# Four attention rows instead of two under a token scatter, and the adding up moved behind the last row

## The chip, the cores and the metric

The kernel runs on one core of one Trainium2 chip. The metric is the device time of one execution in microseconds. The kernel before was timed in three runs, and the median counts.

## The reference

Four transformer layers follow one another on x of shape (16, 256, 128), float32. Each layer normalises x and adds an attention branch and a feed-forward branch to it:

```python
xn = _layernorm(x)
x = x + _L0_attn_ref(xn, ...) + _L0_ffn_ref(xn, ...)   # and so for layers 1 to 3
```

The change concerns layer 0. Its attention has 16 heads of 8 dimensions, rotary embedding and a full softmax over the 256 tokens of one batch row. Its feed-forward is a mixture of 8 experts (128 to 512 to 128, ReLU): each of the 4096 tokens goes to its two most probable experts, each expert keeps at most 1280 tokens (those with the largest gates), and the results are added, weighted by the gates. Layer 1 is a linear recurrence with a dense 15-expert mixture, layer 2 has attention and a top-1 mixture, layer 3 attention with a causal mask and a gated feed-forward.

## The kernel before

x stays in on-chip memory (X, 32 tiles of 128 tokens). A layer begins with `phase_a`: POOL works out the inverse deviations, VectorE (DVE) normalises X into XN, TensorE (PE) transposes, ScalarE (ACT) copies to XT, and the router's logits are made. Then come the turns, `run_turns`: turns -2 to 16, one batch row per turn. In turn n the engines work on several rows at once, as `turn_steps` lists it for all of them: row n+2 is projected (P, heads 6 and 7 of 16), split by POOL into half-precision parts (one addition at line 1008, a cast at 1016, a subtraction at 1018), written to memory by SP (K, line 1597) and read back spread over the partitions by ACT's queue (line 931); row n+1 has its values (V), row scores (S) and row maxima (M); row n has its key scores and exponentials (T; line 894 on ACT) and its weighted sums (O); row n-1 is transposed, divided and added to X (J, line 1513). Turns -2, -1 and 16 do a part of this. Turns inside `LOOPS[layer]` run as a hardware loop of two turns, the others are written out.

Layer 0's mixture works on sorted tokens. In turn -2 `routing` chooses experts and works out each token's place. POOL then scatters the normalised tokens, one indirect DMA for 128 tokens and one of the two choices, 64 in all (`scatter`, line 1058). `SCATTERS` says how many in which turn; in a turn they are spread over the steps S (turn -1) or D (from turn 0; one D per head), in POOL's program order, and POOL does not wait for other engines at a D. Ahead of the 33rd POOL waits for the first 32 and copies new home numbers into XN's last column (line 1057).

72 blocks of 128 sorted tokens follow, six a turn in `BLOCK_TURNS`. Each is a transpose (X), eight matmuls of the block's expert (H: four; Y: four) and a copy to ysb (line 1434); POOL sends the result home, token by token, with an indirect DMA (`send_home`, line 948). SP loads the first six experts' weights at the end of turn -1, and the first six token blocks at the end of the turn ahead of the first block turn, behind a wait for all 64 scatters; later ones are loaded as places come free. In a turn without blocks, PE runs one more matmul per head that nothing uses (`keep_clock`, line 623).

Which tokens an expert keeps is searched bit by bit on DVE and PE (C and c), three steps a turn in `SEARCH_TURNS`; `CAPACITY_TURN` holds the last steps (u, U).

Then the results come home. SP waits for all of `send_home` and issues 16 loads of 256 KB (`load_homes`, line 1584; eight chunks of four tiles, first choice to XN, second to XT) at the start of the turn in `HOME_LOADS`. DVE adds them to X tile by tile (`combine`: two multiply-adds at line 1299, statistics at 1304 and 1307). Layer 1 takes only half of its tokens through `phase_a` ahead of its turns, so layer 0 adds 18 tiles and layer 1's turns the other 14. Before the change these 18 are spread over the D steps from turn 14, head 6, on (`COMBINE_FROM`, `combined_at`).

Of the kernel before, what the change touches and what calls it, by code (L numbers as in the profile page):

```python
# [25 lines left out]
B = 16  # L26
T = 256
NT = B * T // P
# [28 lines left out]
SORTED = (0, 2)  # L57
# [6 lines left out]
HOMES = 1 + max(TOPK[l] for l in SORTED) * NT * P  # L64
ZEROED_BLOCKS = 24
BLOCKS_A_TURN = {0: 6, 2: 3}
BLOCK_TURNS = {0: range(2, 14), 2: range(1, 14)}
SCATTERS = {0: {-2: 8, -1: 18, 0: 19, 1: 19}, 2: {-2: 6, -1: 13, 0: 13}}
SEARCH_STEPS, SEARCHES_A_TURN, MARKS_A_SEARCH = 5, 3, 6
SEARCH_TURNS = range(2, 12)  # L70
CAPACITY_TURN = 12

COMBINE_FROM = {0: (14, 6), 2: (14, 6)}
HOME_LOADS = {0: {14: range(0, 8)}, 2: {14: range(0, 8)}}
HOMES_A_LOAD = 4
GROUPS = NT // 4

# [2 lines left out]
EARLY = {0: GROUPS, 1: 4, 2: GROUPS, 3: 8}  # L80
ADDED = {l: min(4 * EARLY[l + 1] + 2, 2 * (B - 2)) for l in SORTED}
# [9 lines left out]
def blocks_of(layer, n):  # L91

    if layer not in SORTED or n not in BLOCK_TURNS[layer]:
        return 0, 0
    first = BLOCKS_A_TURN[layer] * (n - BLOCK_TURNS[layer][0])
    return first, max(0, min(BLOCKS_A_TURN[layer], BLOCKS[layer] - first))
# [26 lines left out]
LAG = 3  # L123
S_BANKS = {0: 2, 1: 2, 2: 2, 3: 3}
Y_BANKS = {0: 1, 1: 2, 2: 1, 3: 1}
LOOPS = {0: (2, 12), 1: (6, 14), 2: (2, 14), 3: (2, 14)}
PROJECT_AT, VALUES_AT = 6, 8
MAXIMA_AT = (10, 2)
PACK_AT, SPREAD_AT = 9, (12, 15)
# [2 lines left out]
def turn_steps(layer, n):  # L132
# [24 lines left out]
    else:  # L157
        frame = []
        for h in range(H):
# [14 lines left out]
            if ahead and h == MAXIMA_AT[0]:  # L174
                frame += [("M", 0)]
            if layer == 0 and n in SEARCH_TURNS and h < SEARCHES_A_TURN * SEARCH_STEPS:

                k, part = divmod(h, SEARCH_STEPS)
                frame += [("c", 10 * k + part) if part else ("C", k)]
            if layer == 0 and n == CAPACITY_TURN:  # L180
                frame += {2: [("u", 0)], 5: [("U", 0)], 8: [("U", 1), ("U", 2)]}.get(h, [])
# [53 lines left out]
def run_turns(eng, layer, body, unlooped=0, behind_first=None):  # L235

    last = B + 1
    loop_from, loop_to = LOOPS[layer][0], LOOPS[layer][1] - unlooped
    for n in range(-2, loop_from):
        body(Turn(layer, n))  # L240
        if n == -2 and behind_first is not None:
            behind_first()
    with eng.Fori(0, (loop_to - loop_from) // 2) as loop:
        for par in range(2):
            body(Turn(layer, loop_from + par, loop))
    for n in range(loop_to, last):
        body(Turn(layer, n))
# [25 lines left out]
class TurnChain(Chain):  # L273


    def __init__(self, eng, sem, layer):
        super().__init__(eng, sem)
        self.total, self.counts = 0, {}
        self.loop_from, self.loop_to = LOOPS[layer]

# [25 lines left out]
def build(nc, d, out):  # L306
    ctx = ExitStack()
    with ctx:
# [8 lines left out]
        def sem(name):  # L317
            if name not in sems:
                sems[name] = ctx.enter_context(nc.semaphore(name))
            return sems[name]  # L320
# [164 lines left out]
        def place_in(turn, i):  # L485
# [3 lines left out]
            ring = IN_FLIGHT[l]  # L489
            first = per * (turn.n - BLOCK_TURNS[l][0]) + i  # L490
            rounds = first // ring + 1
# [10 lines left out]
        def homes_in(l):  # L502
            return 16 * sum(TOPK[m] for m in SORTED if m <= l)
# [13 lines left out]
        def _(pe):  # L517
# [119 lines left out]
            def take_turn(turn):  # L637
# [4 lines left out]
                for at, (kind, k, local) in enumerate(turn.steps):  # L642
# [29 lines left out]
                    elif kind == "C":  # L672
                        first = SEARCHES_A_TURN * SEARCH_TURNS[0] - 1
                        pe.wait_ge(sem("counted"), PRIMED + turn.count(SEARCHES_A_TURN, k - first))
# [269 lines left out]
        def _(pool):  # L944
# [8 lines left out]
            for l in range(4):  # L953
# [40 lines left out]
                def take_turn(turn):  # L994
# [3 lines left out]
                    halves = []  # L998
                    sorts = SCATTERS[l].get(turn.n, 0) if l in SORTED and turn.loop is None else 0
                    for kind, k, local in turn.steps:  # L1000
# [65 lines left out]
        def _(dve):  # L1066
# [220 lines left out]
            def combine(l, final, stats, tiles, gathered=True):  # L1287


                for t in tiles:  # L1290
                    if t < NT and not gathered and t % 8 == 0:
                        dve.wait_ge(sem(f"ld_x{t // 8}"), 16)
                    if t < NT and gathered:
                        dve.wait_ge(sem(f"fetched{t // HOMES_A_LOAD}"), homes_in(l))
                        for choice in range(TOPK[l]):
                            if choice:
                                chain.wait(final[t])
                            src = XN[:, t, 0:P] if choice == 0 else XT[:, t * P:(t + 1) * P]
                            final[t] = chain.mark(dve.scalar_tensor_tensor(
                                X[:, t, :], src, gk[:, choice, t:t + 1], X[:, t, :], ALU.mult, ALU.add))  # L1300
                    if 1 <= t <= NT:
                        if gathered:
                            chain.wait(final[t - 1])
                        stats[t - 1] = chain.mark(dve.bn_stats(st6[:, (t - 1) % 4, :], X[:, t - 1, :]))
                    if t >= 2:
                        chain.wait(stats[t - 2])
                        last = chain.mark(dve.bn_aggr(MV[:, t - 2, :], st6[:, (t - 2) % 4, :]))
                        if (t - 2) % 4 == 3:
                            chain.wait(last)
                            dve.sem_inc(sem("stats"), 1)  # L1310

            def combined_at(l, n, h):
                in_turns = ADDED[l]
                first_n, first_h = COMBINE_FROM[l]
                steps, at = H * (B - first_n) - first_h, H * (n - first_n) + h - first_h
                return range(in_turns * at // steps, in_turns * (at + 1) // steps) if at >= 0 else ()
# [13 lines left out]
            def take_turn(turn, tc):  # L1330
                l, par, nxt = turn.layer, turn.par, 1 - turn.par
# [8 lines left out]
                def before_x(c=None):  # L1340
                    m = last_x[2 if c is None else c]
                    if m is not None:
                        tc.wait(m)
# [16 lines left out]
                for kind, k, local in turn.steps:  # L1360
# [39 lines left out]
                        if k == 1:  # L1400
                            dve.sem_inc(s("v_ready"), 1)
                    elif kind == "D":
                        if l in SORTED and turn.loop is None:
                            combine(l, *added[l], combined_at(l, turn.n, k))
                    elif kind == "S":
                        j, col = k // NG, 32 * (k % NG) + MAXROW
# [115 lines left out]
                    elif kind == "E":  # L1522
                        before_x()
                if l == 0 and turn.n == LOOPS[0][0] - 1:
                    tc.pad(SEARCHES_A_TURN * MARKS_A_SEARCH)
                tc.leave()

            added = {l: ({}, {}) for l in SORTED}
            for l in range(4):
                phase_a(l)  # L1530
                if l == 0:
                    dve.wait_ge(sem("ld_cst"), full["ld_cst"])
                if l < 3:
                    dve.wait_ge(sem(f"ld_{l}"), full[f"ld_{l}"])
                    if not AHEAD[l]:
                        choose(l, 0)
                if l == 1:
                    if EARLY[l] == GROUPS:
                        choose(l, 1)
                    chain.link(dve.memset(GA[:, :, 15:16], 1.0))  # L1540
                    dve.sem_inc(sem("gates"), 1)
                    dve.wait_ge(sem("lam_tanh"), 1)
                    chain.link(dve.tensor_scalar(lam1[:, :], lamt[:, :], 0.5, 0.5, ALU.mult, ALU.add))
                    chain.link(dve.tensor_scalar(oml[:, :], lamt[:, :], -0.5, 0.5, ALU.mult, ALU.add))
                    chain.link(dve.tensor_copy(lamrow[:, :], lam1[:, :].to_broadcast([P, T])))
                tc = TurnChain(dve, sem(f"L{l}_dve_chain"), l)
                run_turns(dve, l, lambda turn: take_turn(turn, tc),
                          behind_first=(lambda: routing(l)) if l in SORTED else None)
                dve.wait_ge(sem(f"L{l}_x_final"), PRIMED + B)
                if l == 1:  # L1550
                    row_stats(chain, NT - 2)
                    dve.sem_inc(sem("stats"), GROUPS - AHEAD[2])
                if l in SORTED and EARLY[l + 1] == GROUPS:
                    combine(l, *added[l], range(ADDED[l], NT + 2))

        primed = [n for n in sems if n in SHARED_SIGNALS or (n.startswith("L") and not n.endswith("_chain"))]

# [2 lines left out]
        def _(sp):  # L1560
# [55 lines left out]
            def sp_turn(turn):  # L1616
# [3 lines left out]
                ring, per = IN_FLIGHT.get(l, 0), BLOCKS_A_TURN.get(l, 0)  # L1620
                if l in SORTED and turn.loop is None and turn.n in HOME_LOADS[l]:
                    load_homes(l, HOME_LOADS[l][turn.n])
                for kind, k, local in turn.steps:
# [4 lines left out]
                    elif kind == "Y" and l in SORTED:  # L1628
                        first = per * BLOCK_TURNS[l][0]
                        place_ = place_in(turn, k)[0]  # L1630
# [9 lines left out]
                if l in SORTED and turn.n == -1:  # L1640
                    sp.wait_ge(sem("places_ready"), 1 + SORTED.index(l))
                    for k in range(ring):
                        load_weights(l, k, k)
                if l in SORTED and turn.n == BLOCK_TURNS[l][0] - 1:
                    sp.wait_ge(sem("sorted_out"), 16 * NT * sum(TOPK[m] for m in SORTED if m <= l))
# [130 lines left out]
```

## Time and profile before

| | us |
|---|---|
| median of three runs | 1787.87 |
| lowest, highest run | 1781.26, 1794.38 |
| the profiled execution's own time | 1792.37 |
| its span, first to last instruction | 1790.1 |
| PE busy | 1502.5 (84%) |
| DVE busy | 1148.8 (64%) |
| ACT busy | 868.7 (49%) |
| POOL busy | 446.7 (25%) |

The times are shares of one execution; layer 0 with its turns takes about the first third of the span. A busy share is a mean over stages with different limits, so the stages have to be looked at one by one: the rows further down cut layer 0 at the first exponential of each turn. An engine's idle time is put down to the instruction or DMA that ended it; "issue" means that nothing in the profile ended it, "remote" that the releaser is not in the profile.

### The profile page before, as it was taken

How to read it: one execution, taken by the hardware profiler on the slowest of the kernel's cores; microseconds unless marked ns; L12 is line 12 of the kernel's file. 1: busy time of each engine (PE TensorE's matmuls, PEld its weight loads, DVE VectorE, ACT ScalarE, POOL GpSimd, SP SyncE). 2: the span in 40 equal slices, each digit the busy share in tenths (PEclk: the TensorE clock that was granted, in tenths of full speed). 3: DMA queues.
4: the chain of work that ended last, by engine and by line, in shares of the span. 5: the costliest groups of instructions: out<-in, count | busy, mean ns of one | idle time of the engine just before them, and what ended most of it. 6: DMA issues, size and time to landing. Idle time of an engine off the chain costs nothing.

```text
span 1790.1 us, 40935 instructions
## 1 busy us (share of the span) xinstructions
PE 1502.5 (84%) x11707; PEld 944.5 (53%) x11707; DVE 1148.8 (64%) x3266; ACT 868.7 (49%) x1971; POOL 446.7 (25%) x542
## 2 busy tenths in 40 slices
PE   5345799999998969999995688899889699999998
PEld 4112566656665447878884244455554355555554
DVE  6733566666666847666665456566668567777774
ACT  1012344444444524434441145566666168888886
POOL 3465223223223112322222632122223100000000
PEclk9997799999999969999995589899999679999998
DMA  8331344544543422232320233344442111111110
GB/s 263 125 133 57 105 152 130 169 139 138 158 139 99 122 95 95 96 130 107 141 95 21 98 103 111 102 137 138 138 138 76 30 42 52 52 47 48 51 47 10
DMA packets 127879, 184.82 MB, mean 103 GB/s; under 512 B 14656, under 2 KB 107216, under 8 KB 125344
## 3 DMA queue, kind: packets, MB, share of 16 engines
q1 hardware_dynamic: 94864, 144.54, 25.2%
q10 hardware_dynamic: 26112, 25.17, 4.8%
q0 software_dynamic: 6816, 14.02, 2.2%
q8 instruction: 45, 0.74, 0.2%
q14 instruction: 42, 0.34, 0.1%
HBM read 148.44 MB, written 42.84 MB: 107 GB/s over the span
## 4 chain that ended last, share of the span: by engine, by line
PE 58%; DVE 19%; issue 11%; ACT 4%; DMA 3%; POOL 2%; another core or an unknown queue 1%; DVEq 1%; SPq 0%; ACTq 0%; POOLq 0%
PE pO L777 8%; PE pT_ L634 6%; PE pH L568 6%; PE pH L660 6%; PE pY L668 5%; PE pY L581 5%; DVE mx L1411 4%; PE pS L720 3%; PE pS L742 3%; ACT pex L894 2%; PE pT_ L632 2%; PE pT_ L534 2%; DMA stk<-packed_qk 1%; DVE ob L1507 1%; PE pY L589 1%
## 5 line engine op out<-in xcount | busy, mean ns | idle before, releaser
L894 ACT ACTIVATE pex<-pT_ 128x512 f32<-128x512 f32 (+1 forms) x768 | 427.6, 561 | 486.0 <-PE pT_ L634 262.2
L1411 DVE TENSOR_REDUCE mx<-pS 128x2 f32<-128x512 f32 x512 | 347.8, 689 | 158.3 <-PE pS L611 89.3
L634 PE MATMUL pT_<-stk 32*128 32x256 f16 x1024 | 201.3, 282 | 92.5 <-DVE mx L1411 33.3
L948 POOL DMA_INDIRECT home_y<-ysb,home x117 | 115.4, 987 | 543.3 <-DVE ysb L1434 281.6
L611 PE MATMUL pS<-stk 32*128 32x256 f16 x1024 | 207.6, 291 | 28.5 <-DVEq L1154 17.6
L777 PE MATMUL pO<-pex,va 128*9 128x256 f32 (+1 forms) x3072 | 203.9, 386 | 2.7 <-ACT pex L894 2.7
L634 PEld LDWEIGHTS pT_<-stk 32*128 32x128 f16 x1024 | 55.4, 93 | 208.7 <-issue 86.3
L887 ACT ACTIVATE wb<-pH,b 128x256 f32<-128x256 f32 x256 | 107.6, 471 | 112.6 <-PE pH L568 112.2
L581 PE MATMUL pY<-wb,w 128*128 128x256 f32 x512 | 130.9, 392 | 11.0 <-DVE wb L1450 11.0
L568 PE MATMUL pH<-XT,w 128*128 128x256 f32 (+1 forms) x512 | 133.1, 388 | 1.1
L660 PE MATMUL pH<-xsT,wb 128*128 128x128 f32 x888 | 133.3, 295 | 0.3 <-ACT xsT L863 0.3
L898 ACT ACTIVATE pT_<-later 128x384 f32<-128x384 f32 x256 | 126.9, 496 | 8.1
L668 PE MATMUL pY<-wb,hbs 128*128 128x128 f32 x888 | 128.5, 288 | 1.5 <-DVE ysb L1436 0.2
L660 PEld LDWEIGHTS pH<-xsT,wb 128*128 128x128 f32 x888 | 113.1, 199 | 22.3 <-issue 20.4
L1418 DVE SCALAR_TENSOR_TENSOR stk<-pS,stk 128x512 f16<-128x512 f32 x94 | 65.0, 691 | 88.4 <-PE pS L742 70.7
L668 PEld LDWEIGHTS pY<-wb,hbs 128*128 128x128 f32 x888 | 107.4, 191 | 25.8 <-issue 21.1
L923 ACT ACTIVATE xts<-pO 128x256 f32<-128x256 f32 x192 | 73.0, 380 | 91.7 <-PE pO L777 79.2
L581 PEld LDWEIGHTS pY<-wb,w 128*128 128x128 f32 x512 | 96.6, 194 | 32.0 <-DVE wb L1450 14.8
L777 PEld LDWEIGHTS pO<-pex,va 128*9 128x9 f32 x3072 | 67.2, 92 | 82.8 <-issue 33.6
L1058 POOL DMA_INDIRECT sorted_x<-XN,slot x96 | 93.3, 972 | 69.6 <-DVEq L1195 32.1
L1016 POOL CAST qk<-qkf 128x512 f16<-128x512 f32 x48 | 29.7, 618 | 316.4 <-DVE qkf L1387 298.4
L568 PEld LDWEIGHTS pH<-XT,w 128*128 128x128 f32 x512 | 96.5, 193 | 19.9 <-ACT wb L887 7.5
(226 smaller groups left out, 2584.6 us busy)
## 6 DMA issues: line engine op xcount, KB each, us to landing
wb<-in_w SPq DMA_DIRECT2D x72, 514.0 KB
stk<-packed_qk ACTq DMA_DIRECT2D x96, 256.0 KB, 2.7
wb<-in_w SPq DMA_DIRECT2D x39, 578.0 KB
packed_qk<-qk SPq DMA_DIRECT2D x144, 128.0 KB, 2.0
wb<-gates_turned SPq DMA_DIRECT2D x8, 2048.0 KB, 7.1
pex<-gates_turned SPq DMA_DIRECT2D x8, 2048.0 KB, 7.1
xsb<-sorted_x SPq DMA_DIRECT2D x111, 64.5 KB, 3.9
sorted_x<-in_c_places SPq DMA_DIRECT2D x4, 1548.0 KB, 15.5
```

What stands on the lines that cost most here:

```text
L568: ins = pe.matmul(bank[:, half * T:(half + 1) * T], w, XT[:, bass.ts(turn.row(), T)], start=True, stop=True)
L581: ins = pe.matmul(pY[:, 0:T], w2[1][:, 2 * m + half, :], hb[:, m % 4, half * T:(half + 1) * T], start=False, stop=2 * m + half == 15)
L611: return pe.matmul(bank[:, part * T:(part + 1) * T], stk[rows, side, j, part * P:(part + 1) * P], stk[rows, side, j, T:2 * T], start=True, ...
L634: return pe.matmul(bank[:, part * T:(part + 1) * T], key, stk[rows, side, j, 0:T], start=True, stop=True)
L660: ins = pe.matmul(pH[:, local % 2, f * P:(f + 1) * P], wb[:, place_, f * P:(f + 1) * P], xsT[:, ring, :], start=True, stop=True)
L668: ins = pe.matmul(pY[:, 0:P], hbs[:, ring, f * P:(f + 1) * P], wb[:, place_, FF + f * P:FF + (f + 1) * P], start=(f == 0), stop=(f == NF - 1))
L777: ins = pe.matmul(pO[32 * g:32 * g + DH + 1, q0:T], va[:, par ^ back, kc, h, :], pex[:, h % 8, kc * T:kc * T + T - q0], start=(kc == 0), s ...
L887: ins = act.activation(hb[:, k % 4, half * T:(half + 1) * T], bank[:, half * T:(half + 1) * T], ACT.Relu, bias=b1[1][:, 2 * k + half:2 * k ...
L894: ins = act.activation(pex[:, k % 8, 0:n], bank[:, 0:n], ACT.Exp)
L898: ins = act.activation(bank[:, 0:n], later[:, :], ACT.Copy)
L948: pool.indirect_dma_start(YH, bass.IndirectOffsetOnAxis(ap=home[:, place_:place_ + 1], axis=0), ysb[:, place_, :], None).then_inc(sem(f"ho ...
L1411: ins = dve.tensor_reduce(mx[:, :, j, col], bank.rearrange("p (c n) -> p c n", c=2), AX.X, ALU.max)
```

## The change

The constants of layer 0 move: 64 scatters are spread over turns -2 to 3 instead of -2 to 1, the blocks run in turns 4 to 15 instead of 2 to 13, the search in turns 4 to 13 instead of 2 to 11, the capacity steps in turn 14 instead of 12, and the hardware loop covers turns 4 to 13 instead of 2 to 11. Layer 0 drops out of `COMBINE_FROM`: no tile is added in its turns, the home loads are issued at the start of turn 16, and `combine` runs for tiles 0 to 17 behind all turns. Layer 2 is as before.

```diff
-BLOCK_TURNS = {0: range(2, 14), 2: range(1, 14)}
-SCATTERS = {0: {-2: 8, -1: 18, 0: 19, 1: 19}, 2: {-2: 6, -1: 13, 0: 13}}
+BLOCK_TURNS = {0: range(4, 16), 2: range(1, 14)}
+SCATTERS = {0: {-2: 8, -1: 12, 0: 11, 1: 11, 2: 11, 3: 11}, 2: {-2: 6, -1: 13, 0: 13}}
 SEARCH_STEPS, SEARCHES_A_TURN, MARKS_A_SEARCH = 5, 3, 6
-SEARCH_TURNS = range(2, 12)
-CAPACITY_TURN = 12
-
-COMBINE_FROM = {0: (14, 6), 2: (14, 6)}
-HOME_LOADS = {0: {14: range(0, 8)}, 2: {14: range(0, 8)}}
+SEARCH_TURNS = range(4, 14)
+CAPACITY_TURN = 14
+
+COMBINE_FROM = {2: (14, 6)}
+HOME_LOADS = {0: {B: range(0, 8)}, 2: {14: range(0, 8)}}
...
-LOOPS = {0: (2, 12), 1: (6, 14), 2: (2, 14), 3: (2, 14)}
+LOOPS = {0: (4, 14), 1: (6, 14), 2: (2, 14), 3: (2, 14)}
...
                     elif kind == "D":
-                        if l in SORTED and turn.loop is None:
+                        if l in COMBINE_FROM and turn.loop is None:
                             combine(l, *added[l], combined_at(l, turn.n, k))
...
-                if l in SORTED and EARLY[l + 1] == GROUPS:
-                    combine(l, *added[l], range(ADDED[l], NT + 2))
+                if l in SORTED:
+                    combine(l, *added[l], range(ADDED[l] if l in COMBINE_FROM else 0,
+                                                NT + 2 if EARLY[l + 1] == GROUPS else ADDED[l]))
```

## Rows read from the trace of the kernel before

**Rows 1.** The page's first line.

```profile
span 1790.1 us, 40935 instructions
```

**Rows 2.** Busy time by stretch: layer 0's turns 0-3, 12-15, seam; layer 2's turn 0.

```profile
core 0: us, PE busy (x) PEld busy (x) DVE busy (x) ACT busy (x) POOL busy (x), PEclk, DMA share, GB/s
106.90:138.90 32.00, 22.60 (x149) 7.93 (x149) 14.19 (x25) 10.42 (x20) 18.22 (x20) 0.95 0.25 82
138.90:180.90 42.00, 24.08 (x171) 8.94 (x170) 15.73 (x30) 10.74 (x20) 22.17 (x24) 0.70 0.18 53
180.90:223.10 42.20, 34.21 (x265) 22.43 (x266) 21.62 (x62) 15.30 (x33) 10.33 (x11) 0.81 0.35 101
223.10:256.50 33.40, 30.88 (x266) 20.43 (x267) 21.94 (x63) 15.06 (x33) 9.39 (x10) 0.95 0.49 149
522.80:560.90 38.10, 31.68 (x265) 20.32 (x266) 25.34 (x67) 14.96 (x32) 9.33 (x10) 0.91 0.42 128
560.90:590.00 29.10, 28.40 (x260) 18.87 (x260) 17.91 (x42) 14.96 (x32) 9.36 (x10) 1.00 0.27 89
590.00:610.10 20.10, 17.45 (x165) 6.65 (x163) 17.60 (x44) 11.15 (x21) 1.36 (x2) 1.00 0.83 225
610.10:626.00 15.90, 15.16 (x121) 5.56 (x121) 13.78 (x57) 11.06 (x20) 4.34 (x8) 1.00 0.01 3
626.00:630.50 4.50, 2.12 (x24) 1.20 (x24) 1.55 (x6) 0.38 (x1) 0.75 (x1) 1.00 0.00 0
1010.70:1041.20 30.50, 24.15 (x144) 7.78 (x143) 13.67 (x23) 10.45 (x19) 14.87 (x16) 0.61 0.25 81
```

**Rows 3.** Timeline of POOL in turn -1: start, length, instruction, idle time before.

```profile
81.73 0.96 POOL L1058 DMA_INDIRECT sorted_x<-XN,slot  x1 [0.30 <-issue]
...
90.30 1.28 POOL L1008 TENSOR_TENSOR qkf<-qkf 128x512 f32<-128x512 f32 x1
```

**Rows 4.** Line 1058 in layer 0: ns min/median/max, first and last start.

```profile
L1058 POOL DMA_INDIRECT sorted_x<-XN,slot x64: 957/962/1294, 68.4 to 182.4; - x64
```

**Rows 5.** Timelines of POOL, ACT and DVE, turns 0 and 1.

```profile
131.95 0.99 POOL L1058 DMA_INDIRECT sorted_x<-XN,slot  x1 [0.17 <-issue]
...
152.53 0.96 POOL L1058 DMA_INDIRECT sorted_x<-XN,slot  x1 [0.30 <-issue]
...
156.21 0.39 ACT L923 ACTIVATE xts<-pO 128x256 f32<-128x256 f32 x1 [11.46 <-remote]
...
156.27 0.69 DVE L1418 SCALAR_TENSOR_TENSOR stk<-pS,stk 128x512 f16<-128x512 f32 x1 [10.71 <-remote]
```

**Rows 6.** Timelines of POOL and of ACT's queue, turn 1.

```profile
167.70 1.26 POOL L1008 TENSOR_TENSOR qkf<-qkf 128x512 f32<-128x512 f32 x1 [14.22 <-DVE qkf L1377]
...
177.09 0.37 ACTq L931 DMA_DIRECT2D stk<-packed_qk  x1
```

**Rows 7.** Timeline of PE, the first transposes of turn 2.

```profile
186.63 1.00 PE L691 MATMUL pH<-ident,xsb 128*128 128x128 f32 x2 [5.82 <-DMA xsb<-sorted_x]
```

**Rows 8.** Timeline of PE, end of turn 13.

```profile
588.31 1.16 PE L668 MATMUL pY<-wb,hbs 128*128 128x128 f32 x8
...
589.31 0.38 PE L623 MATMUL pT_<-maskb,identb 128*128 128x512 bf16 x1
```

**Rows 9.** Timelines of DVE and of SP's queue, turns 13 and 14.

```profile
589.67 0.28 DVE L1434 COPY ysb<-pY 128x128 f32<-128x128 f32 x1
...
593.12 0.36 SPq L1584 DMA_DIRECT2D XN<-home_y  x1
```

**Rows 10.** DMA issues, 593.4 to 594: count, KB, us from issue to landing.

```profile
XT<-home_y SPq DMA_DIRECT2D x1, 256.0 KB, 3.6
```

**Rows 11.** Timeline of DVE, the last tiles added and layer 1's first normalisations.

```profile
623.35 0.32 DVE L1299 SCALAR_TENSOR_TENSOR X<-XN,gk,X 128x128 f32<-128x128 f32 x1
...
624.26 0.32 DVE L1299 SCALAR_TENSOR_TENSOR X<-XN,gk,X 128x128 f32<-128x128 f32 x1
...
630.47 4.20 DVE L1094 TENSOR_SCALAR XN<-X,MV,rstd 128x128 f32<-128x128 f32 x16 [0.23 <-DVEq L1514]
```

**Rows 12.** DMA queues between 139 and 157 us: packets, MB, share.

```profile
q8 instruction: 1, 0.02, 0.4%
```

## The prediction

> **What bounds the kernel now.** I read the page first, for the span [rows 1], then the busy times by stretch with one stretch per turn of layer 0, then the timeline inside the turns that stand out. The profiled execution took 1792.4 us, 2.3 us more than its span; the median of the runs is 1787.9, so my sum is a difference that I add to the median.
>
> A turn here runs from its first exponential to that of the next one. The reader should look at how far PE's busy time is from each length [rows 2]. Turn 13, with six token blocks, has PE busy 28.4 of 29.1 us: it is bound by PE. Turn 3, the steady kind with blocks and search steps, takes 33.4. The attention-only turns at the front are nothing like that: turn 0 takes 32.0 with PE busy 22.6, turn 1 takes 42.0 with 24.1 and a mean granted clock of 0.70 (so partly at 1.2 instead of 2.4 GHz). Turn 2, the first with blocks, takes 42.2, 8.8 over turn 3. The attention-only turns at the back are short, 20.1 and 15.9, because no further row is projected and packed under them. So the front of layer 0 has slack that is due to the scatter, and the back has the adding up hidden under it. The change touches both.
>
> **Turn -1: a gain.** A scatter occupies POOL for 0.96 us and 0.30 of idle time, 1.26 together. The addition that starts the packing of row 1 stands behind the scatters [rows 3]; with 18 in the turn, 9 run ahead of it, with 12 only 6. Three fewer: 3.8 us. The chain behind that addition (pack, spread, first exponential of turn 0) moves as a whole, so I count all of it.
>
> **Is a scatter dearer under more attention?** All 64 lie between 957 and 1294 ns, median 962 [rows 4], in turns in which DVE is busy and idle alike, so I keep 1.26. The Trainium skill (SBUF — State Buffer, section "Who interferes with whom") says that a DMA issued from GpSimd is held up where VectorE runs operations that lock their shared port; by its figure of about 3.1 us for such a DMA, eleven scatters would take 34 us of POOL in a turn. The row does not show that lengthening, and the row decides.
>
> **Turns 0 and 1 become turns 0 to 3.** Two things lengthen them now.
>
> First, a hold-up. From 131.95 to 152.53 POOL issues 17 scatters with one copy between [rows 5]. In the second half of that burst ScalarE and VectorE wait 11.5 and 10.7 us for a releaser that the profile cannot name, and both go on at 156.2, when the burst has ended. The data that they want (PE's results) are long there. I read it as an effect of a long burst. With eleven per turn the bursts are: six in turn -1 and five in turn 0; then, from turn to turn, five behind the packing and five ahead of the next projection, 10 x 1.26 and a copy, 13 us instead of 21.5. The one into turn 1 is broken, because there the 33rd scatter waits for the first 32 to land. So I take the hold-up in turn 1 as gone and 2 us each in turns 2 and 3.
>
> Second, a chain. In turn 1 the addition runs at 167.70, the spread of the packed rows is issued at 177.09 [rows 6] and turn 2 starts at 180.9: 13.2 us. Two scatters lie inside it, between addition, cast and subtraction; with eleven per turn it is one: 11.9. Ahead of it stands the way from the start of a turn to the addition: 28.8 us in turn 1, of which 10.7 is the hold-up, so at most 18.1, which still has shorter waits of the same kind and the lower clock in it. From below: turn 13 without its blocks, with the clock-keeping matmuls that a turn without blocks has, would be 29.1 - 16.0 + 6.1 = 19.2 (the prices follow below); half of that is 9.6. I take 14.0, so an attention-only turn is 14.0 + 11.9 = 25.9, bounds 21.5 and 30.0. Layer 2 has one such turn, with 13 scatters: 30.5 [rows 2]; it is the nearest row on the high side.
>
> Turn 0 starts with the weight loads still in flight; I take its own 32.0 less one scatter in the chain and 1.2 of hold-up: 29.5. Sum of the four: 29.5 + 25.9 + 2 x 27.9 = 111.2, against 74.0 now: +37.2.
>
> **The first turn with blocks** (2, then 4). PE waits 5.8 us for the first tokens [rows 7], since the last scatters end behind the start of the turn, and 8.8 is lost in all. Behind the addition run ten of a turn's 19 scatters now and six of 11 then: they end four scatters, 5.0 us, earlier, and the turn's start comes 1.3 earlier, so the wait shrinks by 3.8 to about 2. I leave 3.0 of the 8.8 for it and what follows from it: -5.8. The nine turns after it (3 to 11, then 5 to 13) carry the same blocks and search steps: 0.
>
> **The last two turns get the blocks.** A block is a transpose and two groups of eight matmuls of 1.16 us [rows 8], 2.3 us; with the transpose (its first pair, at the low clock, took 1.0 us in [rows 7], so 0.5 at most) 2.7, six of them 16.0. In exchange sixteen clock-keeping matmuls of 0.38 us go, 6.1. Turn 15: 15.9 + 16.0 - 6.1 = 25.8. Turn 14 is filled by VectorE's adding up now; its PE time is 17.5, so 17.5 + 16.0 - 6.1 = 27.4, plus the capacity step, which makes turn 12 9.0 longer than turn 13: 36.4. Together 62.2, where turns 12 and 13 took 67.2: -5.0. The old turns 14 and 15 drop out: -36.0.
>
> **The adding up, now in the open.** Before, its 18 tiles lay under turns 14 and 15, and layer 1's first normalisation started 4.5 us behind turn 15. Now it starts from the last block's result: in turn 13 that copy ran at 589.67 and the first home load was issued at 593.12 [rows 9], 3.4 us later; the second load, issued right behind it at 593.5, landed 3.6 later [rows 10]; so adding starts 7.4 us behind the copy. A tile takes 0.91 us back to back [rows 11], 18 of them 16.4, and the loads (16 on SP's queue) keep ahead of that. With the copy 0.3 ahead of the turn's end and 0.3 for the last step, the normalisation starts 23.8 behind the turn: +19.3. Behind VectorE's wait stand layer 1's normalisations, and PE and ScalarE wait for those; nothing else can fill it. Bounds: 17.5 and 22.9, if the landing takes half or twice as long (no row shows it with the queues as empty as they will be). SP's sixteen issues end ahead of the normalisation, so the queue costs layer 1 nothing.
>
> **Sum.** -3.8 + 37.2 - 5.8 - 5.0 - 36.0 + 19.3 = +5.9 us. Predicted: 1787.9 + 5.9 = 1793.8 us (the profiled execution's own 1792.4 would become 1798.3), no change that can be told (1%, 17.9 us, is about what a measurement of this kernel can tell from none). What the scatter gives back at the front is spent again at the seam to layer 1.
>
> **Rivals.**
> 1. *The hold-up comes back (slower).* If a burst of ten scatters is enough, turns 0 to 3 look like turn 0 now or layer 2's turn 0, about 31.5 each: 126, 14.8 more than my sum: 1808.6. For it: layer 2's turn [rows 2] with 13 scatters. Against: those bursts are longer. It decides from about 31 us per attention-only turn. The same price would come out if the hold-up is not of the burst at all but of program code: between 139 and 157 us the queue that loads instructions has one entry [rows 12], and turns 0 to 3 all stand outside the loop. The Trainium skill (Runtime: NRT & Kernel Launch, section "Instruction fetch mechanics") says that each engine streams its program in blocks and that a taken branch out of the loaded pages stalls it; by that rule shorter bursts would not help. The row has a single packet of 0.02 MB for two engines that go on at the same moment, which speaks against it.
> 2. *No hold-up at all (still no change).* Turn 0 at 27, the others at 24.2: 99.6, 11.6 less: 1782.2. For it: the chain is 11.9 and PE's share of such a turn only 19.2. Against: PE's clock falls while it waits for the spread.
> 3. *The chain is hidden too (faster).* Four turns at PE's 19.2 to 20: 80, 31 less: 1762.6. Against: 11.9 us of packing and spreading behind a projection in mid-turn leave no room for it.
> 4. *The change doesn't do what it says:* the scatters end no earlier against the first blocks, and turn 4 keeps its 5.8 us of waiting: 1799.6, inside my range.
>
> **Chances.** My forecast with rival 4: 0.60; rival 2: 0.14; rival 1: 0.19; rival 3: 0.07. Rival 1 lies partly below the 1% line, my own case partly above it. Faster 0.08, same 0.72, slower 0.20. Range 1776 to 1810: from below rival 2 to just past rival 1.
>
> **What would show it.** After the change turn -1 should be some 4 us shorter; turns 1 to 3 should take 25 to 28 us with no unnamed wait over 4 us in them; PE's wait for the first tokens in turn 4 should be under 3 us; turns 14 and 15 about 36 and 26; and between the last exponential and layer 1's first normalisation PE should be idle some 20 us, with VectorE adding at 0.91 us a tile. An attention-only turn above 30 us, or a seam above 24, would make the forecast wrong on the slow side; turns of 21 us or adding up that overlaps the last turn, on the fast side.

## The result, and the profile after

The kernel after takes 1796.84 us (median of 24 runs, 1789.64 to 1802.61), the kernel before in the same runs 1786.01: 10.8 us more, a ratio of 1.0065 with a 95% interval of 1.0050 to 1.0079. The forecast was 1793.8, no change that can be told at 1%; the rise is clear of the noise of these runs, and under 1%. The profiled execution took 1796.68; it ran the same instructions in a longer span.

```profile
span 1794.4 us, 40935 instructions
```

The busy times by stretch, cut at the same exponentials as [rows 2]: turns 0 to 4, turns 14 and 15, and the stretch from the end of turn 15 to layer 1's first normalisation.

```profile
core 0: us, PE busy (x) PEld busy (x) DVE busy (x) ACT busy (x) POOL busy (x), PEclk, DMA share, GB/s
98.20:128.40 30.20, 23.23 (x153) 7.95 (x153) 14.20 (x25) 10.54 (x20) 14.58 (x16) 0.73 0.39 139
128.40:157.30 28.90, 23.60 (x172) 9.39 (x172) 15.70 (x29) 10.75 (x21) 15.12 (x17) 0.80 0.19 57
157.30:188.70 31.40, 25.03 (x176) 9.67 (x172) 15.59 (x29) 10.87 (x20) 14.11 (x16) 0.77 0.16 46
188.70:219.20 30.50, 24.38 (x170) 9.37 (x166) 15.13 (x29) 10.78 (x20) 12.51 (x14) 0.72 0.17 53
219.20:258.90 39.70, 34.67 (x265) 22.32 (x266) 22.07 (x63) 15.29 (x32) 8.01 (x8) 0.81 0.36 103
552.00:589.30 37.30, 30.87 (x255) 19.82 (x256) 23.87 (x63) 14.98 (x33) 6.18 (x7) 0.86 0.38 115
589.30:613.50 24.20, 24.03 (x206) 16.12 (x207) 4.00 (x17) 14.75 (x32) 5.56 (x6) 1.00 0.20 62
613.50:638.50 25.00, 2.50 (x29) 1.46 (x27) 17.78 (x77) 0.39 (x1) 5.04 (x9) 0.62 0.67 174
```

The reader should see three things. The four attention-only turns take 28.9 to 31.4 us, together 121.0, with PE's clock at a mean of 0.72 to 0.80: shorter than the old turn 1, but none near the 25.9 of the forecast. Turn 15 with its blocks is filled by PE (24.03 of 24.20). And in the last stretch PE is busy for 2.5 us of 25.0.

The stretches of layer 0, side by side (before from [rows 2]; the nine turns from the ends of their neighbours):

| stretch | before | after | measured | forecast |
|---|---|---|---|---|
| up to turn 0 | 106.9 | 98.2 | -8.7 | -3.8 |
| attention-only turns (two, four) | 74.0 | 121.0 | +47.0 | +37.2 |
| first turn with blocks | 42.2 | 39.7 | -2.5 | -5.8 |
| nine turns with blocks and search | 299.7 | 293.1 | -6.6 | 0 |
| last two block turns | 67.2 | 61.5 | -5.7 | -5.0 |
| old turns 14 and 15 | 36.0 | - | -36.0 | -36.0 |
| end of turn 15 to the normalisation | 4.5 | 25.0 | +20.5 | +19.3 |
| sum: start of that normalisation | 630.5 | 638.5 | +8.0 | +5.9 |

Each column is one execution. Experiment 2 has the program of the kernel before in its first two lines, and took 103.3 and 75.9 us there: a few us of a line are variation.

Behind that point the two profiles differ by another -3.7 us. That is variation: over the fourteen profiles of this study the rest of the kernel, which no edit touches, takes 1145 to 1160 us, and the kernel before had the longest.

The timelines of VectorE and of SP's queue behind turn 15: the last block's copy, the first home load, the first tile added, and the normalisation.

```profile
614.06 0.28 DVE L1434 COPY ysb<-pY 128x128 f32<-128x128 f32 x1
...
617.52 0.38 SPq L1585 DMA_DIRECT2D XN<-home_y  x1
...
621.37 0.35 DVE L1299 SCALAR_TENSOR_TENSOR X<-XN,gk,X 128x128 f32<-128x128 f32 x1 [3.29 <-DMA XT<-home_y]
...
638.45 1.89 DVE L1094 TENSOR_SCALAR XN<-X,MV,rstd 128x128 f32<-128x128 f32 x7
```

Copy to first load 3.5 us, load to the first addition 3.85 (3.4 and 4.0 in the forecast), then 17.1 of adding for 18 tiles, 0.95 each (16.4 and 0.91 in the forecast). This is the step that the prediction had best.

### The profile page after: what moved, and what is told of

Its sections match the earlier page's. It is cut to its first block, busy times and chain, and to the rows that moved or that the text cites. A ratio compares the mean times of both kernels' runs of the same rounds, so it can differ in the third digit from the quotient of the medians.

```text
span 1794.4 us, 40935 instructions
## 1 busy us (share of the span) xinstructions
PE 1503.2 (84%) x11707; PEld 942.4 (53%) x11707; DVE 1148.9 (64%) x3266; ACT 867.8 (48%) x1971; POOL 446.8 (25%) x542
## 4 chain that ended last, share of the span: by engine, by line
PE 56%; DVE 15%; issue 13%; DMA 6%; ACT 4%; POOL 2%; SPq 2%; DVEq 1%; ACTq 0%; POOLq 0%
PE pO L777 7%; PE pT_ L634 7%; PE pH L568 6%; PE pH L660 6%; PE pY L668 5%; PE pY L581 5%; DVE mx L1411 3%; PE pS L742 3%; PE pS L720 3%; ACT pex L894 2%; PE pT_ L632 2%; DMA stk<-packed_qk 2%; PE pY L589 1%; DVE ob L1507 1%; SPq L1653 1%
## 5 line engine op out<-in xcount | busy, mean ns | idle before, releaser
L611 PE MATMUL pS<-stk 32*128 32x256 f16 x1024 | 210.4, 294 | 27.8 <-DVEq L1154 17.6
L668 PEld LDWEIGHTS pY<-wb,hbs 128*128 128x128 f32 x888 | 107.4, 191 | 25.8 <-issue 21.1
L777 PEld LDWEIGHTS pO<-pex,va 128*9 128x9 f32 x3072 | 67.2, 92 | 81.8 <-issue 31.9
```

The source lines that it names most:

```text
L611: return pe.matmul(bank[:, part * T:(part + 1) * T], stk[rows, side, j, part * P:(part + 1) * P], stk[rows, side, j, T:2 * T], start=True, ...
L668: ins = pe.matmul(pY[:, 0:P], hbs[:, ring, f * P:(f + 1) * P], wb[:, place_, FF + f * P:FF + (f + 1) * P], start=(f == 0), stop=(f == NF - 1))
L777: ins = pe.matmul(pO[32 * g:32 * g + DH + 1, q0:T], va[:, par ^ back, kc, h, :], pex[:, h % 8, kc * T:kc * T + T - q0], start=(kc == 0), s ...
```

## The experiments

All are variants of the two kernels; the ratios are to the kernel before, timed on the same chip.

**1. How long is an attention-only turn without scatters?** The kernel after with all 64 scatters in turn -2.

```diff
-SCATTERS = {0: {-2: 8, -1: 12, 0: 11, 1: 11, 2: 11, 3: 11}, 2: {-2: 6, -1: 13, 0: 13}}
+SCATTERS = {0: {-2: 64}, 2: {-2: 6, -1: 13, 0: 13}}
```

> The changed kernel with all 64 scatters issued in turn -2, so that turns -1 to 3 have none; nothing is left out. The whole is longer by the scatters that now stand in the open (56 x 1.26 = 71 us, less what turns -1 to 3 get back). Theory A, the scatters slow the attention rows under which they run: turns 0 to 3 fall from 30.2, 28.9, 31.4 and 30.5 to 24 to 26 us each. Theory B, an attention-only row takes about 30 us by itself, through its chain of packing and spreading and the low clock: turns 0 to 3 stay at 28 to 31.

Its turns 0 to 3 by stretch:

```profile
162.70:185.90 23.20, 21.35 (x149) 7.79 (x149) 14.30 (x25) 10.54 (x20) 3.38 (x4) 0.79 0.37 137
185.90:208.70 22.80, 19.27 (x173) 8.05 (x172) 15.55 (x29) 10.83 (x21) 3.38 (x4) 1.00 0.15 43
208.70:232.00 23.30, 20.88 (x173) 8.52 (x173) 15.70 (x29) 10.87 (x20) 3.39 (x4) 0.93 0.14 40
232.00:256.00 24.00, 19.28 (x172) 8.03 (x173) 15.58 (x30) 10.88 (x20) 3.38 (x4) 0.96 0.22 61
```

93.3 us instead of 121.0 for the same rows: 44 scatters cost 27.7 us there, 0.63 each, half of the 1.26 that each occupies POOL. Ahead of turn 0 they cost their full time and more: POOL's addition in turn -1 comes at 151.1 instead of 86.3 us, 64.8 us later for 50 scatters more in front of it, 1.30 each. In all 1829.23 us, ratio 1.0229 (1.0187 to 1.0272).

**2. The seam alone.** The kernel before, with layer 0's 18 tiles added behind all turns.

```diff
-COMBINE_FROM = {0: (14, 6), 2: (14, 6)}
-HOME_LOADS = {0: {14: range(0, 8)}, 2: {14: range(0, 8)}}
+COMBINE_FROM = {2: (14, 6)}
+HOME_LOADS = {0: {B: range(0, 8)}, 2: {14: range(0, 8)}}
...
```

> The kernel before with one part of the change alone: the home loads at the start of turn 16 and the 18 tiles added behind all turns; scatters and blocks as before. If the seam is in the open: the seam goes from 4.5 to 7.4 + 16.4 + some (the blocks end two turns earlier, so the loads can be issued at once and land 4 behind: 4 + 16.4 + 1 = 20 to 22), turns 14 and 15 lose 2 to 4, together +12 to +16 us: 1798 to 1802. If it is hidden by something: less than +6.

1796.56 us, 1.4 below the range that I expected, ratio 1.0058 (1.0030 to 1.0085): the place of the adding up accounts for about as much as the whole change, and what the four rows at the front give back is too little to be told from nothing beside it. The stretch behind turn 15, 4.5 before, becomes 21.6 us with PE busy for 2.1 of them:

```profile
622.40:644.00 21.60, 2.11 (x24) 1.20 (x24) 17.39 (x75) 0.42 (x2) 3.83 (x7) 0.66 0.00 1
```

**3. Three rows, half of the adding up under turn 15.** Fourteen scatters in each of turns -1 to 2, blocks in turns 3 to 14, home loads at turn 15, nine tiles in it and nine behind.

```diff
-SCATTERS = {0: {-2: 8, -1: 12, 0: 11, 1: 11, 2: 11, 3: 11}, 2: {-2: 6, -1: 13, 0: 13}}
+SCATTERS = {0: {-2: 8, -1: 14, 0: 14, 1: 14, 2: 14}, 2: {-2: 6, -1: 13, 0: 13}}
-BLOCK_TURNS = {0: range(4, 16), 2: range(1, 14)}
+BLOCK_TURNS = {0: range(3, 15), 2: range(1, 14)}
...
-COMBINE_FROM = {2: (14, 6)}
+COMBINE_FROM = {0: (15, 7), 2: (14, 6)}
...
```

> Three attention rows under the scatter (8, 14, 14, 14, 14), blocks in turns 3 to 14, the home loads at the start of turn 15, 9 tiles added in turn 15 and 9 behind it. If the seam and the attention rows cost what the two profiles show: one row of 30 less, a seam of about 12.5 instead of 25, a last turn of 16 more, some 4 for more scatters in a row: about 15 to 20 us below the changed kernel, 1777 to 1783 and so 3 to 9 below the kernel before. If the time hangs on the number of scatters in a row (14 as bad as 19): 1785 or more.

A miss: 1790.44 us, ratio 1.0012 (0.9985 to 1.0038). The three turns took 32.0, 38.4 and 35.4 us; with 14 scatters a turn there are unnamed waits of up to 4.7 us in them.

**4. Fewer scatters ahead of turn 0 in the kernel before**, 22 instead of 19 in turns 0 and 1.

```diff
-SCATTERS = {0: {-2: 8, -1: 18, 0: 19, 1: 19}, 2: {-2: 6, -1: 13, 0: 13}}
+SCATTERS = {0: {-2: 8, -1: 12, 0: 22, 1: 22}, 2: {-2: 6, -1: 13, 0: 13}}
```

> The kernel before with 12 scatters in turn -1 as in the change, and 22 instead of 19 in turns 0 and 1. Turn -1 alone: 4 to 9 us shorter. Theory A, scatters slow the rows above them: turns 0 and 1 together 6 to 10 longer, the whole between -3 and +5. Theory B, they don't: the whole 4 to 9 us shorter, 1777 to 1782.

1788.80 us, ratio 1.0004 (0.9981 to 1.0028). Turn 0 started 8.4 us earlier than in the profile before (4.8 earlier than in experiment 2), as in the kernel after; turns 0, 1 and 2 took 38.1, 45.4 and 43.9, which is 11.2 more than before.

**5. Is it program code?** The kernel before, with 64 empty instructions more on ScalarE and on VectorE ahead of turn 0.

```diff
+                for _ in range(64 if (l, turn.n) == (0, -1) else 0):
+                    settle(act, sem("act_settled"))
...
+                for _ in range(64 if (l, turn.n) == (0, 0) else 0):
+                    settle(dve, sem("dve_settled"))
```

> The kernel before, with 64 empty semaphore instructions in ScalarE's program at the start of turn -1 and 64 in VectorE's ahead of turn 0, so that all their later instructions lie 64 places further on; both engines are idle there, so it costs nothing by itself. In every kernel with two or three rows under the scatter the two engines stand still 3 to 15 us in turn 1 at the same instruction of their programs (the copy to xts, the multiply-add to stk). Theory A (the scatters themselves hold the results up): the hold-up of about 11 us stays in turn 1, at the same place or a head from it, and the median within 3 us of the kernel before. Theory C (program code is being loaded there, and the scatters only make it late): the hold-up moves by several heads or is gone from turn 1, and the time falls by up to 10 us.

1790.35 us, ratio 1.0011 (0.9981 to 1.0042); the median is 5.6 us above that of the kernel before, where I expected 3 at most. The hold-up of [rows 5] stands at the same two instructions, with nearly the same length (line numbers shift with the edit); first ScalarE, then VectorE:

```profile
158.25 0.38 ACT L925 ACTIVATE xts<-pO 128x256 f32<-128x256 f32 x1 [11.51 <-remote]
...
158.31 0.69 DVE L1422 SCALAR_TENSOR_TENSOR stk<-pS,stk 128x512 f16<-128x512 f32 x1 [11.44 <-remote]
```

A wait for program code should have moved with the code; this one did not. The Trainium skill (Runtime: NRT & Kernel Launch, section "Instruction fetch mechanics") says that an engine's program comes in blocks of a fixed number of instructions; by that rule 64 empty ones put the end of a block 64 places earlier in the kernel's own work, and this run shows the hold-up staying where it was. For these two engines the code half of rival 1 falls. TensorE's program was not moved, but by the profile of the kernel before it had finished what both wait for by 143.5 us, 12.7 us before they go on:

```profile
140.94 1.90 PE L777 MATMUL pO<-pex,va 128*9 128x256 f32 x16
...
142.77 0.66 PE L742 MATMUL pS<-ident,mx 128*128 128x128 f32 x4
```

**6. Is it POOL's time?** Experiment 1 with POOL copies of 128x640 where the kernel after has its scatters.

```diff
...
+                                for _ in range(sorts * (k + 1) // H - sorts * k // H):
+                                    chain.link(pool.tensor_copy(fill[:, :], XT[:, 0:FILL]))
...
```

> The kernel with all 64 scatters ahead of turn -1 (its turns 0 to 3 took 22.8 to 24.0 us), with eleven POOL copies of 128x640 in each of turns 0 to 3 where the kernel after has its scatters: POOL is busy for about as long, but no DMA is issued by it. The copies' results are used by nothing. Theory P (it is POOL's time: additions and casts that stand behind the scatters): turns 0 to 3 take 28 to 31 us again. Theory D (it is the indirect DMAs: results of other engines come late while they are issued): turns 0 to 3 take 23 to 26 us, the rest being the one copy in the packing's chain.

The four turns by stretch:

```profile
162.80:187.70 24.90, 22.69 (x149) 8.35 (x148) 14.37 (x24) 10.48 (x20) 9.53 (x13) 0.74 0.36 125
187.70:210.60 22.90, 19.55 (x173) 8.08 (x172) 15.58 (x30) 10.90 (x21) 11.72 (x17) 0.98 0.15 45
210.60:235.50 24.90, 21.83 (x173) 8.60 (x172) 15.71 (x29) 10.86 (x21) 10.85 (x15) 0.88 0.12 34
235.50:259.40 23.90, 19.44 (x172) 8.04 (x172) 15.61 (x30) 10.85 (x20) 9.38 (x13) 0.96 0.21 57
```

96.6 us, 3.3 more than without. The copies came out shorter than wanted (0.72 us each, against 1.26 for a scatter with its idle time), so this alone excludes POOL's time only in part: in proportion it would have cost some 16 of the 27.7. The next experiment has POOL's full time.

**7. The same scatters, paced.** The kernel after; each scatter of turns 0 to 3 waits for its head's exponential, and none stands between POOL's addition and subtraction.

```diff
-                            scatter(sorts * (k + 1) // H - sorts * k // H)
+                            paced = l == 0 and turn.n >= 0
+                            at = lambda i: i - min(max(i - 8, 0), 2) if paced else i * 14 // H
+                            part = lambda i: sorts * at(i) // 14 if paced else sorts * i // H
+                            if part(k + 1) > part(k) and paced:
+                                pool.wait_ge(s("T_free"), PRIMED + turn.use("T") + k + 1)
+                                settle(pool, sem("pool_settled"))
+                            scatter(part(k + 1) - part(k))
```

> The kernel after, with the eleven scatters of turns 0 to 3 each held back until the exponential of its head is done (so that no backlog runs as a burst at the start of the next turn), and none between POOL's addition and subtraction. Theory A1 (it is the bursts: several scatters back to back hold up the first heads, and one more scatter stands in the packing's chain): the four turns take 24 to 27 us each instead of 28.9 to 31.5, and the time falls by 10 to 20 us against the kernel after, to 1777 to 1787. Theory A2 (each scatter costs its share wherever it lies, some 0.6 us): the turns stay at 28 to 31, and the time within 4 us of the kernel after.

```profile
98.00:122.00 24.00, 21.37 (x149) 7.81 (x148) 14.27 (x24) 10.46 (x20) 11.74 (x13) 0.80 0.43 155
122.00:148.10 26.10, 20.78 (x173) 8.53 (x172) 15.59 (x29) 10.74 (x20) 14.31 (x17) 0.93 0.21 65
148.10:175.30 27.20, 22.35 (x175) 9.13 (x173) 15.60 (x29) 10.87 (x20) 14.32 (x16) 0.87 0.21 63
175.30:203.40 28.10, 23.62 (x171) 9.33 (x171) 15.70 (x30) 10.91 (x21) 14.10 (x16) 0.82 0.20 59
203.40:245.90 42.50, 34.56 (x265) 22.23 (x266) 21.55 (x62) 15.33 (x33) 9.91 (x11) 0.80 0.34 100
```

105.4 us for the four turns instead of 121.0, and 1783.61 us in all, ratio 0.9983 (0.9961 to 1.0004), against 1.0065 for the kernel after. POOL spent the same on the scatters; here are the groups of line 1058 in the kernel after and of the same line (now 1064) in the paced one, the second with POOL waiting 41.3 us for the exponentials:

```profile
L1058 POOL DMA_INDIRECT sorted_x<-XN,slot x64 | 62.5, 976 | 36.4 <-DVEq L1195 18.7 <-issue 16.2 <-POOL qkf L1008 1.1
```

```profile
L1064 POOL DMA_INDIRECT sorted_x<-XN,slot x64 | 62.0, 969 | 72.7 <-ACT pex L894 41.3 <-DVEq L1201 18.7 <-issue 12.7
```

The price is in the last stretch: the last scatters end later against turn 4, which takes 42.5 instead of 39.7.

One thing these rows do not separate. Over the four turns PE is busy for 96.2 us in the kernel after, 88.1 in the paced one and 80.8 in experiment 1, with the same matmuls: where its inputs come late its granted clock is lower too (0.72 to 0.80, 0.80 to 0.93, 0.79 to 1.00). So a part of the 27.7 us may be PE's lower clock and not the late results alone; how large a part, no run shows.

**8. Which half of that edit?** The new places without the wait.

```diff
-                            if part(k + 1) > part(k) and paced:
-                                pool.wait_ge(s("T_free"), PRIMED + turn.use("T") + k + 1)
-                                settle(pool, sem("pool_settled"))
```

> The kernel after with the one half of the paced version's edit: no scatter between POOL's addition and subtraction, the eleven of a turn on the other fourteen heads, but without the wait for the exponentials, so that a turn's first seven still run back to back. The paced version has turns 0 to 3 of 24.0, 26.1, 27.2 and 28.1 us, the kernel after 30.2, 28.9, 31.4 and 30.5. If the wait does the work (bursts), this one gives only the packing's chain back, 1.3 us a turn: turns 0 to 3 some 116 us together, the time 4 to 7 us below the kernel after. If the two scatters' place does it, the four turns come to 105 to 109 us and the time to that of the paced version, 12 to 14 us below the kernel after.

1805.63 us, ratio 1.0094 (1.0062 to 1.0126), no better than the kernel after, whose interval it overlaps, and not the gain of 4 us or more that I expected. I had expected the packing's chain to give back 1.3 us a turn; instead the eleven scatters now stood in one piece (five, a copy, six), and the four turns took 31.1, 32.0, 33.0 and 30.0. So the wait does the work, 126.1 to 105.4 us, and the place alone gives nothing back. The timelines of POOL, PE and VectorE shortly ahead of turn 3 show what happens: the first and the last of six scatters in a row, and between them PE's scores and VectorE's reading of them.

```profile
189.88 0.98 POOL L1061 DMA_INDIRECT sorted_x<-XN,slot  x1 [0.17 <-issue]
...
190.28 0.27 PE L611 MATMUL pS<-stk 32*128 32x256 f16 x1
...
193.36 0.69 DVE L1414 TENSOR_REDUCE mx<-pS 128x2 f32<-128x512 f32 x1 [6.53 <-remote]
...
196.21 0.96 POOL L1061 DMA_INDIRECT sorted_x<-XN,slot  x1 [0.30 <-issue]
```

The scores are written by 190.55; VectorE has been idle for over 3 us by then and still starts only 2.8 us later, and PE's next scores wait for VectorE in turn.

**9. An earlier start alone.** The kernel before, with the first six weight loads at the end of turn -2 instead of turn -1.

```diff
-                if l in SORTED and turn.n == -1:
+                if l in SORTED and turn.n == (-2 if l == 0 else -1):
```

> The kernel before, with layer 0's first six weight loads (3 MB) issued by SP at the end of turn -2 (about 68 us) instead of turn -1 (96 to 102 us), where they run beside the spread of row 1. In the kernel before that spread is issued at 97.8 us and lands 8.5 us later; in other turns a spread lands in about 4. If the loads hold it up, turn 0 starts 3 to 5 us earlier and the median falls by as much, to 1782 to 1784. If not, turn 0 starts within 1 us of 106.9 and the time is the same.

1784.76 us, ratio 0.9989 (0.9963 to 1.0015), and not the 3 to 5 us less that I had expected. The spread does land sooner: issued at 97.23, first exponential at 101.11, 5.8 us earlier than in the profile before and 2.2 earlier than in experiment 2. But turn 0 then takes 36.6 us, and ends at 137.7, where it ended at 138.9 before and at 137.2 in experiment 2: the scatters end when they did, and the heads behind them wait.

```profile
97.23 0.89 ACTq L931 DMA_DIRECT2D stk<-packed_qk  x2
101.11 0.60 ACT L894 ACTIVATE pex<-pT_ 128x512 f32<-128x512 f32 x1 [53.10 <-issue]
...
155.25 0.38 ACT L923 ACTIVATE xts<-pO 128x256 f32<-128x256 f32 x1 [11.53 <-remote]
```

**10 to 12. Pacing where all or half of the adding up stays covered.** The pacing of experiment 7 in the kernel before; in the three rows of experiment 3; and in three rows with 18, 13, 13 and 12 scatters in turns -1 to 2, none at a turn's last three heads, and the weights of experiment 9.

```diff
-SCATTERS = {0: {-2: 8, -1: 14, 0: 14, 1: 14, 2: 14}, 2: {-2: 6, -1: 13, 0: 13}}
+SCATTERS = {0: {-2: 8, -1: 18, 0: 13, 1: 13, 2: 12}, 2: {-2: 6, -1: 13, 0: 13}}
...
+                            at = lambda i: i - min(max(i - 8, 0), 2) - max(i - 13, 0)
+                            part = lambda i: sorts * at(i) // 11 if paced else sorts * i // H
...
```

> The kernel before with the pacing alone: each of the 19 scatters of turns 0 and 1 waits for its head's exponential, none between addition and subtraction. If the bursts are what costs (as the paced four rows suggest), turns 0 and 1 go from 32.0 and 42.0 us to 27 to 31 each, bounded below by POOL (19 scatters of 1.26 and 3.4 for the packing, 27.3); turn 2 keeps its 42, as its tokens are no earlier; in all 12 to 18 us less than the kernel before, 1768 to 1774. If only a low number of scatters in a turn lets pacing help, turns 0 and 1 stay at 35 or more and the time within 5 us of the kernel before.

> The version with three rows under the scatter (14 in each of turns -1 to 2, half of the adding up under turn 15) with the same pacing. Its turns 0 to 2 took 32.0, 38.4 and 35.4 us unpaced; paced I expect 25 to 29 each, turn 3 at 39 to 42 (tokens as late as before, against the turn's start), the seam as it was: 16 to 22 us less than unpaced, 1769 to 1775.

> The same three rows, paced, with 18, 13, 13 and 12 scatters in turns -1 to 2, none at a turn's last three heads either (so none runs into the next turn's first heads), and the weights loaded at the end of turn -2. Ahead of turn 0 two scatters more (2.5 us) against some 4 us from the earlier weights: turn 0 starts at 98 to 101. Turns 0 to 2 26 to 29 each, and PE's wait for the first tokens in turn 3 under 3 us instead of 3 to 5, so turn 3 at 36 to 40. 2 to 5 us less than the three paced rows without this, 1765 to 1772.

On a chip where the kernel before took 1778.48 they took 1772.72, 1770.35 and 1766.95 us; ratios 0.9945 (0.9910 to 0.9980), 0.9936 (0.9907 to 0.9966) and 0.9919 (0.9884 to 0.9953). All three are faster than the kernel before, by under 1% but with an interval that ends below 1, and so than the kernel after with its 1.0065; the last is lowest, though its interval overlaps the others'. The two rows gained less than half of what I expected: with 19 scatters there is little left to pace, and turns 0 and 1 of the first of the three show POOL busy for 20.6 and 22.1 us.

```profile
103.40:134.30 30.90, 23.52 (x153) 8.28 (x153) 14.18 (x24) 10.47 (x19) 20.59 (x23) 0.96 0.36 126
134.30:169.00 34.70, 21.91 (x166) 8.99 (x166) 15.19 (x29) 10.88 (x21) 22.12 (x24) 0.80 0.19 60
```

The last of the three has turns 0 to 2 of 29.0, 29.3 and 26.9 us, and PE's first tokens wait 2.3 us instead of 5.0 in the second:

```profile
188.75 0.47 PE L692 MATMUL pH<-ident,xsb 128*128 128x128 f32 x1 [2.34 <-DMA xsb<-sorted_x]
```

## Why the prediction was right, and where it was not

The time and the sign of the sum were right: +10.8 us measured, +5.9 forecast, both inside 1%. Of the reason given (what the front gains is spent again at the seam) experiment 2 shows the second half: the seam alone costs about as much as the whole change. The front's gain is not shown by the runs' times; the table has -12.5 us for everything but the seam, forecast -13.4, and 6.6 of that are variation. So the sum is nearer than its terms, and that is in part luck: errors of +9.8 and +3.3 us (attention-only turns, first block turn) meet -4.9 and -6.6, most of which is variation from one execution to the next.

- **Attention-only turns: the step that failed.** I took the hold-up of [rows 5] as an effect of a long burst that bursts of ten escape, left 2 us each for turns 2 and 3, and put the way to the addition at 14.0. It was 15.7 to 18.5, and from the addition to the next turn 11.9 to 13.2. Without any scatter the same two pieces take 12.1 to 13.7 and 9.4 to 11.9 (experiment 1). So 14.0 was nearly the price of a turn without scatters, and the hold-up does not vanish in short bursts: it falls into pieces of 1 to 5 us. The longest unnamed one in turns 1 to 3 of the kernel after:

```profile
187.29 0.69 DVE L1411 TENSOR_REDUCE mx<-pS 128x2 f32<-128x512 f32 x1 [4.78 <-remote]
```

That bursts of scatters are the cause was named rightly, as experiments 1, 7 and 8 show; their size was off by 9.8 us for the four turns. With a mean of 30.3 us they lie nearer to rival 1 (31.5) than to my 27.8; rival 1's other half, program code, was wrong.

- **Turn -1: right, but short.** The addition came 4.0 us earlier, as said (86.31 for 90.30). Most of the rest of the 8.7 is a transfer I had not looked at, and mostly not the change's doing: from the issue of the spread, beside 3 MB of weight loads, to the first exponential it takes 9.1 us in the profile before and 5.1 after. First the kernel before, then after:

```profile
97.81 0.89 ACTq L931 DMA_DIRECT2D stk<-packed_qk  x2
106.88 0.60 ACT L894 ACTIVATE pex<-pT_ 128x512 f32<-128x512 f32 x1 [58.70 <-issue]
```

```profile
93.09 0.89 ACTq L931 DMA_DIRECT2D stk<-packed_qk  x2
98.19 0.60 ACT L894 ACTIVATE pex<-pT_ 128x512 f32<-128x512 f32 x1 [50.22 <-PE pT_ L634]
```

The first of experiments 10 to 12 has the program of the kernel before up to turn 0, and its spread as long behind the first weight load (1.45 us), and it takes 6.0:

```profile
97.40 0.89 ACTq L931 DMA_DIRECT2D stk<-packed_qk  x2
103.38 0.60 ACT L894 ACTIVATE pex<-pT_ 128x512 f32<-128x512 f32 x1 [55.55 <-PE pT_ L634]
```

Turn 0 starts there at 103.4, in experiment 2 at 103.3; against these the gain is 5 us, not 8.7.

- **First block turn: mis-sized.** PE's wait for tokens shrank from 5.8 [rows 7] to 3.1 us where I said about 2, and the turn lost 6.3 over a steady one where I left 3.0.

```profile
221.54 0.47 PE L691 MATMUL pH<-ident,xsb 128*128 128x128 f32 x1 [3.14 <-DMA xsb<-sorted_x]
```

- **The nine turns: 0 was right; the -6.6 is variation from one execution to the next.** With the same program in these turns experiments 1, 6, 7 and 8 took 300.4, 300.9, 296.8 and 297.8 us.
- **Turns 14 and 15: right.** 37.3 and 24.2 against 36.4 and 25.8 (six blocks of 2.7 us are 16.2 and not 16.0, which moves nothing). PE's work fills turn 15, as the price of a block said; in turn 14 PE is busy for 30.9 of 37.3 us.
- **The seam: right.** 25.0 against 23.8, every piece of it within a microsecond.

Both signs that I named for "wrong on the slow side" came true: three of the four turns were above 30 us, and the seam was above 24. Turns 1 to 3 were to take 25 to 28 us and took 28.9 to 31.4. The wait for the tokens (3.1, said to be under 3) and one unnamed wait of 4.8 us (said to be under 4) missed narrowly too.

## What to carry to other kernels

The scatters that POOL issues in program order ran as a burst wherever POOL had nothing to wait for. Most of what they cost here was not POOL's time but the lateness of other engines' results, so try letting each wait for the work beside it. Spreading the burst over more rows with the adding up in the open made the kernel slower (1.0065), pacing it in the two rows that it had made it faster (0.9945): look at what was hidden under the rows that are pushed to the end. Moving the start of turn 0 forward gained nothing where the train of scatters ended it (experiments 4 and 9).

## What the runs showed that was not expected

While POOL issues indirect DMAs back to back, ScalarE and VectorE start late on results of PE that are long written: 2.8 us late in the example of experiment 8, and 10.7 to 15.6 us in turn 1 of every kernel with 19 or 22 unpaced scatters in a turn, always at the same two instructions. POOL copies of comparable number do not do it, and neither do eleven scatters a turn with pauses; with 19 paced ones a turn (the first of experiments 10 to 12) unnamed waits of up to 6.5 us stay. The Trainium skill (SBUF — State Buffer, section "Who interferes with whom") says that TensorE and ScalarE wait for no other engine at the on-chip memory's ports and that DMAs do not contend with compute engines there; the runs show ScalarE late beside these DMAs all the same. They do not show that the ports are the reason. Through what they are held up, and whether a semaphore or a write comes late, no row here shows; that stays open.

From the issue of a spread of 512 KB to the first exponential of turn 0 it takes 4.9 to 9.1 us where the weight loads are issued within 1.5 us of it, and 3.9 and 4.1 us in the two kernels that issue them a turn earlier (experiment 9 and the last of 10 to 12). The distance to the first load does not settle it: 1.5 us of it gave 9.1 us in the kernel before and 6.0 in the first of experiments 10 to 12. What makes the difference between these two executions stays open.
